# Expert tiles fetched and run in three phases while the last token group is still being routed

## The edit

- The table of tiles is made in three parts. After 8 chunks are ranked, at least 9 tiles are certainly full, whatever the routing; after 12 chunks 17 are; the last 22 follow when all chunks are ranked. VectorE makes the first part between attention steps, the other two between tile steps.
- SyncE fetches phase 0 once the rows of groups 0 and 1 are written, phase 1 once group 2's are, phase 2 once group 3's rows and the padding are. There is a semaphore for each group. There are 16 buffers instead of 8.
- The last group's normalisation, logits, choice of experts, ranks and weights are put between tile steps on ScalarE, TensorE and VectorE (`beside`). GpSimd raises the last group's softmax to a power of e itself, since ScalarE has the gelu table by then, and writes the last group's rows after placing tiles 0 to 6.
- The low part of the gate weights, `w_lo`, is made by GpSimd during attention instead of by VectorE ahead of the tiles.
- The tile loops are unrolled. For tiles 0 to 17 the output uses one PSUM bank instead of two, since the last group's logits and ranks need the other. Some attention products move to other places in TensorE's order, and oT lies in another bank.

```diff
-BUFS = 8
+BUFS = 16
 FULL = T * K // P
 TILES = FULL + E - 1
-ROUNDS, REST = divmod(TILES, BUFS)
+QUOTA = [0]
+for _chunks in (8, 12):
+    QUOTA.append((_chunks * P * K - E * (P - 1) + P - 1) // P)
+QUOTA.append(TILES)
+PHASES = len(QUOTA) - 1
+CUM0 = 4
+POW_AT, ROWS_AT = 5, 7
...
+        def tiles(eng, *stages, beside=lambda k: None):
+            for k in range(TILES + max(lag for lag, _ in stages)):
                 for lag, stage in stages:
...
+                    if 0 <= k - lag < TILES:
+                        stage(k - lag, (k - lag) % BUFS)
+                beside(k)
... SyncE
+            def fetch(k):
+                b = k % BUFS
+                at = sp.snap(rows_at[k % 8], min_val=0, max_val=SPARE + (NSPARE - 1) * P)
+                if k >= BUFS:
+                    sp.wait_ge(placed[b], 16 * (k // BUFS))
+                sp.dma_start(zin[:, b, :], zbuf[bass.ds(at, P), :]).then_inc(zin_loaded[b], 16)
+
+            def fetch_phase(p):
+                ahead = range(QUOTA[p], min(QUOTA[p] + 8, QUOTA[p + 1]))
+                sp.wait_ge(table_done, p + 1)
+                for k in ahead:
+                    look_up(k)
+                for g in (range(0, 2), range(2, 3), range(3, 4))[p]:
+                    sp.wait_ge(scattered[g], 16 * K * GROUP)
+                for k in ahead:
+                    fetch(k)
+                for k in range(ahead.stop, QUOTA[p + 1]):
+                    look_up(k)
+                    fetch(k)
... GpSimd
+            def split_low(parts):
+                for e in parts:
+                    pool.wait_ge(w_hi_done, e + 1)
+                    pool.tensor_tensor(w_lo[:, e, :], w_g[:, e, :], w_hi[:, e, :].bitcast(F32),
+                                       ALU.subtract).then_inc(w_lo_done, 1)
...
+            scatter(last - 1, (0,))
             roots(last)
-            scatter(last - 1)
-            scatter(last)
+            scatter(last - 1, (1, 2, 3))
...
-                pool.sem_inc(scatter_go, 1)
...
+            for k in range(0, POW_AT):
+                place(k)
+            pool.wait_ge(dlog_done, GROUPS)
+            pool.tensor_tensor(R1["elog"][:, :], const("euler"), R1["dlog"][:, :], ALU.pow).then_inc(elog_done, 1)
+            for k in range(POW_AT, ROWS_AT):
+                place(k)
+            scatter(last)
+            for k in range(ROWS_AT, TILES):
+                place(k)
... TensorE
+            def beside(k):
+                if k == 3:
+                    turn_last_z()
+                if k == 5:
+                    last_logits()
+                if k == 8:
+                    ranks(last)
... ScalarE
+            def beside(k):
+                if k == 1:
+                    normalise(last, ahead)
+                if k == 4:
+                    copy_last_zT()
+                if k == 5:
+                    copy_logits(last)
... VectorE
+                    if route == 1 and is_last(g) and i >= 3:
+                        table(0, i - 3)
...
+            def beside(k):
+                if k == 0:
+                    shifts_of(last)
+                    normalise_behind()
+                if k in (1, 2, 3):
+                    table(1, 2 * k - 2)
+                    table(1, 2 * k - 1)
+                if k in (5, 6, 7):
+                    choose(last, 2 * k - 7)
+                    choose(last, 2 * k - 6)
+                if k in (9, 10, 11):
+                    weigh_and_place(last, 2 * k - 16)
+                    weigh_and_place(last, 2 * k - 15)
+                if k == 11:
+                    ve.wait_ge(rank_used, GROUPS)
+                    ve.tensor_copy(cnt_i[:, :], base[:, :]).then_inc(cnt_done, 1)
+                if 11 <= k < 17:
+                    table(2, k - 11)
```

More of the change, by code:

```diff
@@ L33 @@
 SPARE = E * REGION
-BUFS = 8
+BUFS = 16
 FULL = T * K // P
 TILES = FULL + E - 1
-ROUNDS, REST = divmod(TILES, BUFS)
+QUOTA = [0]
[3 more added lines that the diff above has]
+PHASES = len(QUOTA) - 1
+MOST = max(b - a for a, b in zip(QUOTA, QUOTA[1:]))
+CUM0 = 4
+POW_AT, ROWS_AT = 5, 7
 NSPARE = TILES - FULL
@@ L47 @@
 for _name, _n in (("tri", P), ("stri", P), ("ident", P), ("ones", P), ("block", H * HE), ("desc", GROUP * E),
-                  ("tok", CHUNKS * K), ("ebase", E), ("tile", TILES), ("half", 2 * GROUP), ("pad", PADS)):
+                  ("tok", CHUNKS * K), ("ebase", E), ("tile", MOST), ("row", MOST), ("euler", GROUP), ("half", 2 * GROUP), ("pad", PADS)):
     CONST[_name] = (_at, _at + _n)
@@ L156, in build @@
         cnt_i = sb("cnt_i", [P, E], I32)
-        nt_f = sb("nt_f", [P, E])
         nt_i = sb("nt_i", [P, E], I32)
         nt_s = sb("nt_s", [P, E], I32)
[L160 to L163, removed]
-        skip = sb("skip", [P, E])
[L165 to L170, removed]
+        cum = [sb(f"cum{i}", [P, CUM0 + E]) for i in range(4)]
+        mcum = sb("mcum", [P, E + 1])
+        taken = sb("taken", [P, E])
+        done_rows = sb("done_rows", [P, PHASES + 1, E + 1])
+        moved = sb("moved", [P, E])
+        skip0 = sb("skip0", [P, E])
+        skip = sb("skip", [P, E])
+        past = sb("past", [1, MOST, E])
+        pskip = sb("pskip", [1, MOST, E])
+        te_f = sb("te_f", [1, MOST])
+        tr_f = sb("tr_f", [1, MOST])
         tile_e = sb("tile_e", [1, TILES], I32)
@@ L251, in build @@
         route_done = sem("route_done")
-        scattered = sem("scattered")
+        wr0_loaded = sem("wr0_loaded")
+        scattered = [sem(f"scattered{g}") for g in range(GROUPS)]
         rs_loaded = sem("rs_loaded")
@@ L326, in after, with yout_ps, rank_of @@
                 eng.wait_ge(signal, count)
-        def tiles(eng, *stages):
-            def step(k, n, rounds=0):
-                for lag, stage in stages:
[L334 to L343, removed]
+        def yout_ps(k):
+            return B[6 + (k % 2 if k >= QUOTA[-2] else 0)][:, 0:D]
+        def rank_of(g):
+            return last_rank_ps if g == GROUPS - 1 else rank_ps
+        def tiles(eng, *stages, beside=lambda k: None):
+            for k in range(TILES + max(lag for lag, _ in stages)):
+                for lag, stage in stages:
+                    if 0 <= k - lag < TILES:
+                        stage(k - lag, (k - lag) % BUFS)
+                beside(k)
         block = ctx.enter_context(nc.Block())
@@ L372, in _, with look_up @@
                 load(g)
+            rows_at = [sp.alloc_register(f"tile_row{b}") for b in range(8)]
+            def look_up(k):
+                sp.reg_load(rows_at[k % 8], tile_r[0:1, k:k + 1])
+            def fetch(k):
[16 more added lines that the diff above has]
+                    fetch(k)
+            fetch_phase(0)
+            fetch_phase(1)
             sp.wait_ge(cnt_done, 1)
@@ L382, in _ @@
             sp.dma_start(zbuf[SPARE:, :].rearrange("(b p) r -> p b r", p=P), pads[:, E:, :]).then_inc(padded, 16)
-            sp.wait_ge(table_done, 1)
-            first_rows = []
+            sp.wait_ge(padded, 16 * (E + 1))
+            fetch_phase(2)
             for b in range(BUFS):
[L387 to L409, removed]
+                sp.wait_ge(placed[b], 16 * ((TILES - b + BUFS - 1) // BUFS))
             for g in range(PAIRS):
@@ L457, in scatter @@
                             zbuf, bass.IndirectOffsetOnAxis(ap=slot[:, g, r, j:j + 1].bitcast(U32), axis=0),
-                            rows[:, GROUP * g + j, r, :], None).then_inc(scattered, 16)
+                            rows[:, GROUP * g + j, r, :], None).then_inc(scattered[g], 16)
+            def split_low(parts):
[3 more added lines that the diff above has]
+                                       ALU.subtract).then_inc(w_lo_done, 1)
             def step(g, m, route):
+                low = GROUP * g + m - 4
+                w_parts = range(2 * low, 2 * low + 2) if 0 <= low < E // 2 else ()
                 if route == 0:
@@ L466, in step @@
                     outer(g, m + 2)
+                if w_parts:
+                    split_low(w_parts)
                 if route == 0 and g >= 2:
@@ L526, in prefix @@
                 pe.wait_ge(phi_done, n + 1)
-                after(pe, oT_done, n - 1)
+                after(pe, qT_done, n)
                 pe.transpose(qT_ps, qk[:, s, 0:D], const("ident")).then_inc(qTp_done, 1)
@@ L541, in state, with inter @@
                           skip_group_check=True).then_inc(state_done, 1)
+            def inter(g, m):
+                n = GROUP * g + m
                 pe.wait_ge(qT_done, n + 1)
@@ L549, in turn_o @@
                 pe.wait_ge(o_done, n + 1)
-                pe.wait_ge(qT_done, n + 2 if exists(g, m + 1) else CHUNKS)
+                after(pe, y_used, n)
                 pe.transpose(oT_ps, o[:, m % 2, :], const("ident")).then_inc(oTp_done, 1)
@@ L555, in put_out @@
                 n = GROUP * g + m
-                after(pe, y_used, n)
+                pe.wait_ge(oT_done, n + 1)
                 pe.matmul(y_ps, const("ident"), xs[:, at(n), :].rearrange("p c d -> p (c d)"),
```

(166 more changed lines are left out.)

72 lines of the change are left out of this document (26 added, 46 removed).

## What the kernel has to compute

```python
# x: 2048 tokens x 128; 16 heads of 8; E = 8 experts, K = 2, HID = 256
q = elu(x @ Wq.T) + 1; k = elu(x @ Wk.T) + 1; v = x @ Wv.T
kv_cumsum = cumsum(einsum('blhd,blhe->blhde', k, v), axis=1)
out = einsum('blhd,blhde->blhe', q, kv_cumsum) / clip(einsum(q, cumsum(k)), 1e-06)
x = layernorm(x + out.reshape(b, l, 128) @ Wo.T)
# router: RMS norm of x, logits over 8 experts, softmax, top 2, renormalised -> combine
gate0 = einsum('bld,ehd->bleh', x, gating_w[:, 0])
gate1 = einsum('bld,ehd->bleh', x, gating_w[:, 1])
out = einsum('bleh,ehd,ble->bld', gelu(gate0) * gate1, linear_w, combine)
x = layernorm(x + out)
```

## Baseline

| | us |
|---|---|
| median of 3 runs | 226.75 (226.18 to 227.38) |
| profiled execution | 227.32 |
| its span | 225.5 |
| PE busy | 158.5 |
| VectorE (DVE) busy | 152.4 |
| GpSimd (POOL) busy | 122.3 |
| ScalarE (ACT) busy | 92.0 |

### One profiled run, no edit

The page is one execution under the profiler, slowest core; times in us unless marked ns, Lnnn a source line. Parts: engine busy times, 40 slices in busy tenths (PEclk is TensorE's granted clock), DMA queues, the critical chain, the costliest instruction groups (busy, mean ns, idle before and its releaser), DMA issues.

```text
span 225.5 us, 3612 instructions
## 1 busy us (share of the span) xinstructions
PE 158.5 (70%) x780; PEld 113.9 (51%) x781; DVE 152.4 (68%) x485; ACT 92.0 (41%) x312; POOL 122.3 (54%) x110
## 2 busy tenths in 40 slices
PE   2698999867697859874151007999999999970650
PEld 0255656444564636652141005878888888850530
DVE  0489999999979996896437922656666666623760
ACT  2314755563154510463312002555665656610370
POOL 6684343573238986272477730365665665661660
PEclk9999999999799785997555555999999999998575
DMA  5749300000000010011012534032333232215632
GB/s 158 217 113 403 112 15 15 12 12 0 0 28 0 24 44 18 12 46 30 0 59 71 155 87 90 12 95 74 94 86 89 82 94 82 67 41 187 222 103 62
DMA packets 18623, 17.52 MB, mean 78 GB/s; under 512 B 2880, under 2 KB 16192, under 8 KB 18480
## 3 DMA queue, kind: packets, MB, share of 16 engines
q1 hardware_dynamic: 16304, 12.66, 19.0%
q0 software_dynamic: 2304, 4.69, 6.4%
HBM read 10.61 MB, written 6.73 MB: 77 GB/s over the span
## 4 chain that ended last, share of the span: by engine, by line
PE 25%; issue 22%; DVE 19%; POOL 18%; DMA 9%; ACT 2%; SPq 1%; POOLq 1%; DVEq 0%; ACTq 0%
POOL zbuf L456 7%; POOL both L487 6%; DVE prod L940 5%; DVE num L947 4%; PE bank L533 4%; PE bank L520 3%; PE bank L700 3%; POOL root L448 3%; PE bank L689 2%; DMA zin<-zbuf 2%; DMA pl<-both 2%; PE bank L690 2%; PE bank L691 2%; DMA both<-yout,zin 2%; PE bank L728 2%
## 5 line engine op out<-in xcount | busy, mean ns | idle before, releaser
L487 POOL DMA_INDIRECT both<-yout,zin x39 | 37.2, 953 | 33.6 <-issue 18.0
L442 POOL TENSOR_TENSOR kv<-v,qk 128x1152 f32<-128x1152 f32 x16 | 34.8, 2175 | 17.8 <-DVE qk L914 17.7
L533 PE MATMUL bank<-kv,C 128*128 128x432 f32 (+1 forms) x96 | 38.5, 538 | 2.3 <-DVE prod L940 2.3
L456 POOL DMA_INDIRECT zbuf<-rows,slot x32 | 31.6, 989 | 14.4 <-issue 8.7
L533 PEld LDWEIGHTS bank<-kv,C 128*128 128x128 f32 x96 | 19.1, 216 | 18.6 <-issue 14.5
L940 DVE TENSOR_TENSOR prod<-bank,qk 128x432 f32<-128x432 f32 (+1 forms) x48 | 24.8, 549 | 3.2 <-PE bank L533 2.9
L700 PE MATMUL bank<-w_l,actT 128*128 x156 | 24.6, 280 | 1.1 <-ACT actT L876 1.1
L700 PEld LDWEIGHTS bank<-w_l,actT 128*128 128x128 f32 x156 | 20.5, 190 | 8.5 <-issue 8.4
L1193 DVE COPY yout<-bank 128x128 f32<-128x128 f32 x39 | 11.4, 292 | 18.6 <-PE bank L700 18.6
L680 PE MATMUL bank<-C,zin 128*128 128x128 f32 x39 | 11.4, 292 | 17.5 <-DMA zin<-zbuf 17.5
L947 DVE TENSOR_REDUCE num<-prod 128x144 f32<-128x1152 f32 x16 | 21.6, 1353 | 0.5
(11 more groups left out here) (140 smaller groups left out, 312.5 us busy)
## 6 DMA issues: line engine op xcount, KB each, us to landing
zin<-zbuf SPq DMA_DIRECT2D x39, 65.0 KB, 1.8
w_g<-in_gate_w SPq DMA_DIRECT2D x4, 512.0 KB, 5.9
pl<-both SPq DMA_DIRECT2D x8, 256.0 KB, 5.2
xTs<-in_xT SPq DMA_DIRECT2D x16, 64.0 KB, 2.2
w_l<-in_lin_w SPq DMA_DIRECT2D x1, 1024.0 KB, 9.2
out<-pl SPq DMA_DIRECT2D x8, 128.0 KB, 1.8
both<-yout,zin POOLq DMA_INDIRECT x39, 2.2
zbuf<-pads SPq DMA_DIRECT2D x8, 65.0 KB, 2.0
```

The costliest lines, as they stand in the source:

```text
L442: pool.tensor_tensor(kv[:, s, :].rearrange("p (h e d) -> p h e d", e=HE, d=HD), a, b, ALU.mult).then_inc(kv_done, 1)
L456: pool.indirect_dma_start(zbuf, bass.IndirectOffsetOnAxis(ap=slot[:, g, r, j:j + 1].bitcast(U32), axis=0), rows[:, GROUP * g + j, r, :], N ...
L487: pool.indirect_dma_start(both, bass.IndirectOffsetOnAxis(ap=zin[:, b, D + 1:D + 2].bitcast(U32), axis=0), yout[:, b, :], None).then_inc(p ...
L533: pe.matmul(pre_ps[b][:, 0:c1 - c0], const("tri"), kv[:, s, c0:c1], start=True, stop=True)\
```

## Forecast, written ahead of the run

The last group's row writes, then 22 tiles at TensorE's pace, bound it: tile 17 at 153.5, plus 31 and 8 us, gives 192.5 against 202.5. That is 10 us less, 1 us taken back: 217.5 us, range 212 to 223.

## Measured

New time over old: 0.9647, so faster.

The changed kernel takes 219.47 us, the median of 4 runs (217.63 to 220.20), against 227.06 us (226.18 to 229.82) for the kernel before, measured again: a ratio of 0.9647, 95% interval 0.9594 to 0.9699, so 7.6 us less by the medians. The ratio and its interval leave out the run of 229.82 us of the kernel before, since it lies over 1.5% above the fastest run of that kernel. The profiled execution of the changed kernel was the fastest of its four, 217.63 us with a span of 215.8 us; the other three had spans of 217.2 to 218.4.

The account below looks back on a forecast made before the run.

Parts of the forecast that it names:

- What bounds it: Tiles after attention: when the last group's rows are written sets the end, since 22 tiles wait for them; 10 us less.
- The slots: Last group's routing on VectorE: step 1 starts at 115, 22 to 23 us of work, slots ready at about 138.
- From the rows to the first tile behind them: After the last group's eight row writes end at 148 to 150: 4.3 us, as before, until tile 17 is transposed.
- The forecast of 153.5 for tile 17: First tile behind the last group's rows: transposed on TensorE at about 153.5.
- The tiles: Last 22 tiles on TensorE: 21 x 1.475 = 31 us, and 8 us from last transpose to last send.
- GpSimd: GpSimd's own work after the row writes: 32 x 1.27 = 41 us, ends at 190 and does not bind.
- Attention: Attention stretch, bounded by VectorE: 1 us taken back for the first table and the low weights on GpSimd.
- The way to the slower side: Cross-engine waits at clock 0.50 push last slots to 149 or later, attention grows 2 us: 229 us; slower 0.08.

## Looking back

### Why the prediction was right, and where its terms were off

**The cause.** The kernel became 7.6 us faster (227.06 to 219.47 us) because TensorE runs 17 of the 39 expert tiles while the last token group is being routed and its rows written, where it had been idle: in 120 to 136 us it was busy 0.00 us before and 15.98 us after. With the phases and the interleaving taken out and everything else of the change left in, the kernel took 229.93 us, against 218.60 for the changed kernel on the same chip. So this overlap is worth 11.3 us, and the rest of the change costs about 3.

**What bounds it.** The forecast said that the end is set by the moment at which the last group's rows are ready, plus 22 tiles at TensorE's pace. The traces agree. The last row write ends 14.0 us later than before (145.8 against 131.8), 25.5 us of tile work no longer lie behind it, and the last result goes out at 192.73 instead of 201.57.

**The slots.** Forecast: VectorE waits for the last group's root, its next step starts at 115, its own work of 11 tiles and some 40 small instructions fills the time, and the slots are ready at 138. Measured: VectorE's first work of that step at 115.2, slots at 135.7. The start was right, but the path was not. The terms of the forecast, 11 x 1.1 and 40 x 0.22 us, give 20.9 us and not the 22 to 23 that it wrote down. That 20.9 meets the measured 20.5 by luck: VectorE was busy for only 14.6 us of it, with small instructions that start about 0.1 us apart where they do not depend on each other and 0.22 us apart where they do. TensorE was busy for 20.1 us, at a granted clock of 0.50 in 115 to 119 and 0.81 in 119 to 123, and about nine tenths of the chain of waits in 115 to 136 lie on it. So TensorE, which had the last group's transposes, logits and ranks to do beside the tiles, set the time of the slots; the forecast had counted none of its time there.

**From the rows to the first tile behind them.** Forecast 4.3 us, as before; measured 6.9 us (145.8 to 152.7). This is the term that was mis-sized. I took the wait to be that for the row data alone. In the changed kernel the padding goes out after the last counts at 135.8, takes until 142.5 to issue and until 147.9 to land, and eight register reads of 2.4 us in all follow before the first fetch. With the reads moved ahead of the wait for the padding the kernel took 216.29 us against 218.60. The forecast of 153.5 for tile 17 takes the row writes to end at 149.2. They ended 3.4 us earlier than that, 2.3 of it from the slots, and the gap behind them was 2.6 us longer. So the measured 152.7 came close to the forecast partly by luck.

**The tiles.** Forecast 39 us from the first transpose behind the last rows to the end of the last send; measured 41.0 (152.69 to 193.69). Transposes 17 and 18 are 2.9 us apart and not 1.475: TensorE had been almost idle for 10 us, and the granted clock was 0.50 in 152 to 156, the lower of its two levels, 1.2 GHz, and 0.74 in 156 to 160. From 160 to 187 it was 1.00 and TensorE busy throughout. The Trainium skill, "TensorE: Matmul & The Clock Gate", Part 1, has these two levels as half rate when idle and full rate when busy. The trace agrees: the hole of 16 us in the kernel before was followed by 0.50 in 134 to 138, and that of 10 us in the changed kernel by 0.50 in 152 to 156. The forecast priced all 22 tiles at the full clock and put the restart at nothing. With the three phases kept but no hole between them, the same stretch took 37.5 us to the start of the last send, against 40.0 here. In the kernel before, too, the pace was not unbroken, as the forecast had it: its 38 steps from the first to the last transpose took 58.5 us, 2.5 us more than 38 at 1.475.

**GpSimd.** Forecast: it does not bind after the row writes. The trace agrees: from tile 17 on its sends wait for VectorE's copies, 0.52 us each time. Its instruction is 0.96 us long and the data land 2.3 us after its start in the median, and up to 3.5 us for the row writes. The Trainium skill, "Perfetto Trace Analysis", section "DMA Instruction — SWDGE (GPSIMD)", says that the end shown for such an instruction is when the descriptors are written and not when the data have moved. The trace agrees, and what waits for rows has to be counted from the landing.

**Attention.** The forecast took back 1 us for the first table and the low weights. Group 2's slots started at 109.9 against 109.6 in the profiled executions, 0.3 us; in the other four profiled executions, of this kernel again and of its three variants, they started at 110.1 to 111.7, so one execution does not settle this term. With everything but the overlap the kernel lost 3.0 us. Its last group's root started 4.8 us later than before, 2.8 us of it behind two row writes that the change puts ahead of it, and its tile stretch was 2.5 us shorter. The forecast had counted the two writes, but no gain in the tiles.

**The number.** Forecast 217.5 us in a range of 212 to 223, a fall of 9.3 us from 226.75; measured 219.47, a fall of 7.6 from 227.06. The profiled execution took 217.63 us. Executions of this kernel differ by 2.6 us among themselves, and the median lies 1.8 us above the profiled one; no trace shows a cause for that part. The way to the slower side, slots at 149 or later, did not come about: between 115 and 136 VectorE never waited for more than 1.0 us at a time.

**What the forecast did not see.** It priced the phases and the interleaving of the last group's routing with the tiles as one. The phases give the gain, and the interleaving is not needed for it. With three phases kept, the last group's routing run ahead of the tiles, and the padding sent ahead of phase 1, the kernel took 214.51 us. That is 15.4 us less than the kernel with neither, and 4.1 us less than the changed kernel, although its first tile started 14 us later. The last row write then ended at 134.9 instead of 145.8, the 17 tiles that need no last rows filled the wait, and TensorE had no hole between the phases. How much of the 4.1 us is the interleaving's own cost stays open: with the interleaving kept and only the eight register reads moved ahead of the wait for the padding the kernel took 216.29 us, and the 1.8 us between the two are not clear of the noise.

### What to carry to other kernels

When work is pulled ahead of a late input, first ask which chain delivers that input, and let nothing of the new work stand in it: start time is worth less than an unbroken run to the end. Here the independent tiles filled the wait just as well when they started 14 us later. Price the gap between "the producer issued its last write" and "the consumer's first read lands" by all its parts, here row data, padding, and the queue's own register reads, since the part that was hidden before can be the last to arrive after. Add up the work of every engine that takes part in an interleaved stretch, and not only that of the engine which delivers the result. And compare such a change with one that keeps everything but the overlap: here that showed a loss of 3 us beneath a gain of 11.

### What the runs showed of the hardware

- SyncE's read of a register from SBUF took about 0.27 us each time. With one ahead of each, eight padding writes of 65 KB took 6.1 us to issue, and eight reads in a row took 2.4 us on the path to the first fetch.
- The last padding write, of 455 KB, landed 5.4 us after its issue while GpSimd's indirect writes ran beside it, and the last row write in the kernel with the eight reads moved ahead 4.2 us after the start of its issue, against a median of 2.3 us for row writes in the changed kernel. In the kernel before the last row write took 3.05 us.
- GpSimd's indirect DMAs of 128 rows follow each other every 1.27 us (0.96 and 0.30 of issue) whenever nothing holds them back. In the kernel before, the sends showed 0.52 us of issue ahead of each, but at TensorE's pace of 1.475 us a tile that gap was not GpSimd's own limit: it is 0.52 us in the changed kernel as well, without the extra semaphore step and the hardware loop, and put down there to VectorE's copies.
